# Cross attentions: scores as three products over 32 partitions, issued in turn with the products of probabilities and v

## The chip, the cores and the metric

One core of one Trainium2 chip runs the whole program. The metric is the device time of one execution in microseconds (us). TensorE (PE) multiplies, and its weight loads are listed apart as PEld; VectorE is DVE, ScalarE is ACT, GpSimd is POOL, and SyncE (SP) starts the transfers.

## The reference

Two decoder layers run over `x` of 16 x 128 x 256 (batch, sequence, width), each `x = x + block(layernorm(x))`: a state space block, a cross attention, a mixture of experts, a self attention, a second cross attention and a second mixture. The change lies in the two cross attentions alone. Both have 16 heads of 16 values; the second has masks:

```python
Q = proj(Q_input, W_q, b_q)
K = proj(K_input, W_k, b_k)
V = proj(V_input, W_v, b_v)
scale = 1.0 / jnp.sqrt(jnp.float32(D))
scores = jnp.einsum('bhqd,bhkd->bhqk', Q, K) * scale
scores = jnp.where(padding_mask[:, None, None, :], NEG, scores)
scores = scores + causal_mask
attn = jax.nn.softmax(scores, axis=-1)
ctx = jnp.einsum('bhqk,bhkd->bhqd', attn, V)
...
return ctx @ W_o.T + b_o
```

## The kernel before

`cross_attention(core, w, name, masked)` is called twice, for `x0` (no masks) and `x1` (masked). Both write tiles that the trace calls `x_...`. The stages of the program follow each other; nothing of a neighbour runs inside a cross attention.

**Slots.** One slot treats one batch and four heads (two pairs), so there are four slots to a batch (`ROWS`) and 64 in a cross attention. A slot's scores are four 128x128 squares, which fill one PSUM bank of `ps_s`. Two batches make a unit of eight slots (`US`); there are eight units. The loop body holds two units, and what does not fit it is written out before and behind.

**A step of PE.** Each engine runs `step(k, c)` for c = 0, 1, 2, ... in order. PE's step has this order before the change: the scores of slot c (four float32 products of all 128 partitions, L971, each recorded as two passes); four transposes of the probabilities of slot c-2 (L981, into `ps_t`); the products of probabilities and v of slot c-3 (four float32 products with 17 moving columns, L995, each recorded as two passes, into `ps_o`). After that, by place: the transposes of `mixed` (L1005, c%4 = 0), the output projection (L87 to L89 on `ps_p`, six passes, c%4 = 1), and for the next unit the transposes of context and x (L924, c%8 = 3, eight passes), the projections of k and q (c%8 = 5, 24 passes) and that of v (c%8 = 6, 12 passes). `product` (L84) writes a float32 product as three float32r passes of high and low parts.

**Heads apart.** A head has 16 of the 128 partitions. The product over 128 partitions is made right by eight copies of q, each zeroed outside one head: `q_all` (ACT, L1050) is multiplied by a column of `side` four times on ACT (`even_heads`, L1057) and four times on DVE (`odd_heads`, L1133) for each unit. `k_t` is one float32 tile (L1045 on ACT or L1125 on DVE).

**The other engines.** For slot c, DVE takes the maximum of the scores and subtracts it (L1194, L1196; masked: DVE adds the mask at L1188 and takes the maximum at L1191, POOL subtracts at L897), and ACT takes the exponential in place (L1076). In the same step ACT copies the transposed probabilities of slot c-2 from `ps_t` to `probs_t` (L1071), ahead of that exponential. At c%4 = 3 DVE divides a finished batch by its sums (L1177, L1178, tile `x_mixed`), ahead of the scores of its own step, and PE's next products into `ps_o` wait for that. At c%4 = 1 DVE makes the low part of the turned `mixed` (L1201, `x_mixed_lo`), behind the scores of that step, and PE's output projection waits for it.

**Waits of PE.** The scores wait for the bank of `ps_s` from two slots ago (`taken`); the transposes for the exponential of slot c-2 (`probs_ready`) and for a free `ps_t`; the products with v for the copy of slot c-3 (`probs_copied`), which ACT made in step c-1:

```python
                        pe.wait_ge(s["probs_copied"], 2 + n + 1)
                        if (c - USE) % US == 0:
                            pe.wait_ge(s["v_taken"], t + 1)
                        if r == 0:
                            pe.wait_ge(s["mixed_ready"], b + 1)
```

The self attention (L2422) comes into the reading below: its scores are products over 64 partitions (`k_t[part]`, `q_t[part]`, eight on partitions 0 to 63 and eight passes on 64 to 127), with products over 128 partitions before and behind them.

Of the kernel before, what the change touches and what calls it, by code (L numbers as in the profile page):

```python
# [7 lines left out]
ALU = mybir.AluOpType  # L8
# [8 lines left out]
P = 128  # L17
# [742 lines left out]
def cross_attention(core, w, name, masked):  # L760
# [22 lines left out]
    with ExitStack() as ctx:  # L783
# [11 lines left out]
        side = sb("side", [P, SIDES])  # L795
        b_scaled = sb("b_scaled", [P, KT])
        context = sb("context", [P, UB, DM])
        if masked:
# [8 lines left out]
        q_all = sb("q_all", [P, KT, UT])  # L807

        q = [[sb(f"q{i}_{h}", [P, KT, UT]) for h in range(SIDES)] for i in range(2)]
        k_t = [sb(f"k{i}", [P, KT, UT]) for i in range(2)]  # L810
# [12 lines left out]
        names = ("w_loaded w_high w_low side_set variance_ready scale_ready cn_loaded cn_turned cn_high "  # L823
                 "cn_low k_ready k_taken v_ready v_taken xn_ready bias_added xn_turned xn_high xn_low q_ready q_scaled "
                 "q_even q_odd scores_ready scores_taken scores_masked shift_ready probs_ready probs_turned "
# [34 lines left out]
        with nc.Block() as block:  # L860
# [45 lines left out]
            def _(pe):  # L906
# [7 lines left out]
                def turn(t, first=False):  # L914
# [3 lines left out]
                    if not first:  # L918
                        pe.wait_ge(s["v_taken"], t)
                        pe.wait_ge(s["q_scaled"], t)  # L920
# [34 lines left out]

                def step(k, c):
                    n, t, _, there = at(k, c, 0)
                    if there:

                        r, cols = c % ROWS, slice(c // ROWS % UB * SEQ, (c // ROWS % UB + 1) * SEQ)  # L960
                        i = c // US % 2
                        pe.wait_ge(taken, n + 1)
                        if c % US == 0:
                            pe.wait_ge(s["k_taken"], t + 1)
                        if c % US < ROWS:
                            pe.wait_ge(s["q_even"], ROWS * t + r + 1)
                            pe.wait_ge(s["q_odd"], ROWS * t + r + 1)
                        for m in range(KT):
                            for o in range(2):
                                j = 2 * m + o  # L970
                                last = nc.tensor.matmul(ps_s[c % 2][:, j * SEQ:(j + 1) * SEQ],  # L971
                                                        q[i][2 * r + o][:, m, cols], k_t[i][:, m, cols],
                                                        start=True, stop=True)
                        last.then_inc(s["scores_ready"], 1)
# [9 lines left out]
                    n, t, b, there = at(k, c, USE)  # L984
                    if there:

                        r, i = (c - USE) % ROWS, (c - USE) // US % 2
                        pe.wait_ge(s["probs_copied"], 2 + n + 1)
                        if (c - USE) % US == 0:
                            pe.wait_ge(s["v_taken"], t + 1)  # L990
                        if r == 0:
                            pe.wait_ge(s["mixed_ready"], b + 1)
                        for j in range(4):
                            head = SIDES * (j // 2) + 2 * r + j % 2
                            last = nc.tensor.matmul(ps_o[:, head * VW:(head + 1) * VW],  # L995
                                                    probs_t[:, (c - USE) % 2, j * SEQ:(j + 1) * SEQ],
                                                    v[:, i, (c - USE) // ROWS % UB, head, :], start=True, stop=True)
                        last.then_inc(s["heads_ready"], 1)
# [27 lines left out]
            def _(ac):  # L1026
# [5 lines left out]
                ac.wait_ge(s["side_set"], 1)  # L1032
# [8 lines left out]
                def take(t, i):  # L1041
                    if not masked:
                        ac.wait_ge(s["k_ready"], t + 1)
                        for m in range(KT):
                            last = nc.scalar.activation(k_t[i][:, m, :], ps_f[0][:, m * UT:(m + 1) * UT], ACT.Identity,  # L1045
# [3 lines left out]
                    for m in range(KT):  # L1049
                        last = nc.scalar.activation(q_all[:, m, :], ps_f[1][:, m * UT:(m + 1) * UT], ACT.Identity,  # L1050
                                                    bias=b_scaled[:, m:m + 1], scale=HD ** -0.5)
                    last.then_inc(s["q_scaled"], 1)

                def even_heads(t, i, pairs):
                    ac.wait_ge(s["q_scaled"], t + 1)
                    for r in pairs:
                        nc.scalar.activation(q[i][2 * r][:], q_all[:], ACT.Copy,  # L1057
                                             scale=side[:, 2 * r:2 * r + 1]).then_inc(s["q_even"], 1)

                def front(t):  # L1060
                    turned_high(t)
                    take(t, 0)
                    even_heads(t, 0, range(ROWS))

                def step(k, c):
# [22 lines left out]
                    for half in range(2):  # L1088
                        if ahead(c, 6 + half):
                            even_heads(t + 1, (c // US + 1) % 2, (2 * half, 2 * half + 1))  # L1090
# [4 lines left out]
            def _(dve):  # L1095
# [25 lines left out]
                def take_k(t, i):  # L1121
                    dve.wait_ge(s["k_ready"], t + 1)
# [1580 lines left out]
```

## Time and profile before

| what | us |
|---|---|
| median of 3 runs | 2234.47 (2230.86 to 2234.52) |
| the profiled execution | 2231.94 |
| its span, first to last instruction | 2230.1 |
| granted TensorE clock over the span, share of full | 0.887 |
| first to last scores product of the first cross attention | 648.3 to 853 |
| the same of the second | 1564.9 to 1784 |

Two levels of the clock occur, 1.2 and 2.4 GHz; a granted clock of 0.77 is a mean of stretches at either. A busy time of PE is the union of recorded instructions, which overlap: the start-to-start distance of neighbours, not their duration, is the price of a pass.

### The profile page before, as it was taken

To read this page: it belongs to the slowest core of one execution; us is meant where nothing else is said; L and a number is where in the kernel's file an instruction comes from. 1 tells how busy PE (TensorE), PEld (TensorE's weight loads), DVE (VectorE), ACT (ScalarE), POOL (GpSimd) and SP (SyncE) were. 2 spreads that over 40 slices of the span, in tenths; PEclk is the share of its full clock that TensorE was granted. 3 is DMA by queue.
4 is the path that set the end of the run, shared out by engine and by line. 5 is a ranking of instruction groups with operands and counts; after the bars stand their busy time and mean duration, and the time that the engine had idled before them with its cause. 6 is when DMAs were issued, how large, how long until landed. Compare 5 with 4: busy or idle time off the path is not lost. (4 is left out here: it accounts for less than half of the span.)

```text
span 2230.1 us, 34135 instructions
## 1 busy us (share of the span) xinstructions
PE 1722.9 (77%) x12269; PEld 1580.9 (71%) x12269; DVE 1560.5 (70%) x2378; ACT 1253.1 (56%) x2388; POOL 805.6 (36%) x427
## 2 busy tenths in 40 slices
PE   5465756655669997999999978996898954999980
PEld 2355545545669996889999976885888844999980
DVE  3998989989956665447767565665767654767756
ACT  4577766756535554447888633332544424888860
POOL 2988887787610000140000143442333344000005
PEclk8786868777789998999999998997999966999995
DMA  5001000001010002035666338001000016665623
GB/s 178 29 30 38 30 29 29 30 30 37 10 38 11 9 5 83 20 107 194 216 222 208 115 101 295 0 0 40 11 10 9 0 47 227 219 223 205 219 96 106
DMA packets 91799, 195.54 MB, mean 88 GB/s; under 512 B 16848, under 2 KB 66640, under 8 KB 80016
## 3 DMA queue, kind: packets, MB, share of 16 engines
q1 hardware_dynamic: 73952, 165.86, 21.7%
q0 software_dynamic: 6144, 16.79, 2.3%
q10 hardware_dynamic: 11568, 11.14, 1.5%
q8 instruction: 79, 1.29, 0.2%
q14 instruction: 56, 0.46, 0.1%
HBM read 150.37 MB, written 43.38 MB: 87 GB/s over the span
## 5 line engine op out<-in xcount | busy, mean ns | idle before, releaser
L87 PE MATMUL e_u<-e_xnt_lo,e_w_hi 128*128 128x256 f32 (+1 forms) x800 | 255.5, 319 | 32.9 <-DVE e_w_lo L2188 14.7
L384 PE MATMUL m_ps_t<-ident,m_h 128*128 128x128 f32 x512 | 102.5, 366 | 219.3 <-DVE m_h L686 189.2
L88 PE MATMUL e_a<-e_w_hi,e_hid_lo 128*128 128x256 f32 x928 | 262.8, 283 | 0.0
L87 PE MATMUL e_a<-e_w_lo,e_hid_hi 128*128 128x256 f32 x928 | 262.7, 283 | 0.0
L89 PE MATMUL e_a<-e_w_hi,e_hid_hi 128*128 128x256 f32 x928 | 262.6, 283 | 0.0
L384 PEld LDWEIGHTS m_ps_t<-ident,m_h 128*128 128x128 f32 x512 | 81.4, 188 | 232.8 <-DVE m_h L686 201.6
L88 PE MATMUL e_u<-e_xnt_hi,e_w_lo 128*128 128x256 f32 (+1 forms) x800 | 242.7, 303 | 0.0
L89 PE MATMUL e_u<-e_xnt_hi,e_w_hi 128*128 128x256 f32 (+1 forms) x800 | 242.2, 303 | 0.0
L671 DVE RECIPROCAL m_quot<-m_quot 128x512 f32<-128x512 f32 x64 | 212.8, 3331 | 27.6 <-POOL m_quot L266 27.3
L1738 DVE TENSOR_TENSOR e_hid_lo<-e_hid,e_hid_hi 128x256 fp32r<-128x256 f32 (+1 forms) x216 | 108.7, 504 | 172.9 <-ACT e_hid_hi L1554 170.7
L1547 ACT ACTIVATE e_hid<-e_u,e_b 128x256 f32<-128x256 f32 (+1 forms) x216 | 115.8, 536 | 138.6 <-PE e_u L89 136.6
L87 PEld LDWEIGHTS e_u<-e_xnt_lo,e_w_hi 128*128 128x128 f32 x800 | 154.3, 193 | 45.3 <-DVE e_w_lo L2188 19.1
L87 PEld LDWEIGHTS e_a<-e_w_lo,e_hid_hi 128*128 128x128 f32 x928 | 178.0, 192 | 3.1 <-DVE e_hid_lo L1738 0.2
L88 PEld LDWEIGHTS e_a<-e_w_hi,e_hid_lo 128*128 128x128 f32 x928 | 177.8, 192 | 2.5
L89 PEld LDWEIGHTS e_a<-e_w_hi,e_hid_hi 128*128 128x128 f32 x928 | 177.7, 192 | 0.0
L560 ACT ACTIVATE m_ps_e<-m_delta,m_half_rate 128x512 f32<-128x512 f32 x128 | 83.3, 683 | 149.5 <-DVE m_h L686 149.5
L395 PEld LDWEIGHTS m_ps_y<-ident,m_ht 128*128 128x128 f32 x1024 | 159.6, 244 | 8.4 <-issue 8.3
L395 PE MATMUL m_ps_y<-ident,m_ht 128*128 128x128 f32 x1024 | 161.3, 325 | 0.0
L89 PEld LDWEIGHTS e_u<-e_xnt_hi,e_w_hi 128*128 128x128 f32 x800 | 154.4, 193 | 5.8
L88 PEld LDWEIGHTS e_u<-e_xnt_hi,e_w_lo 128*128 128x128 f32 x800 | 154.9, 194 | 2.9
L686 DVE TENSOR_TENSOR_SCAN m_h<-m_decay,m_ps_e 128x1024 f32<-128x1024 f32 x64 | 146.3, 2286 | 2.2
L295 POOL TENSOR_TENSOR m_wb<-m_den,m_quot 128x2048 f32<-128x2048 f32 x32 | 144.9, 4528 | 2.5
(388 smaller groups left out, 4886.2 us busy)
## 6 DMA issues: line engine op xcount, KB each, us to landing
e_raw<-in_e_W SPq DMA_DIRECT2D x90, 1024.0 KB, 4.8
m_b_all<-m_rows SPq DMA_DIRECT2D x32, 512.0 KB, 3.6
regions<-zeros SPq DMA_DIRECT2D x1, 16384.0 KB, 53.3
sorted_out<-e_block_out ACTq DMA_DIRECT2D x42, 256.0 KB, 2.2
e_block_in<-regions SPq DMA_DIRECT2D x23, 256.0 KB, 3.3
e_b<-in_e_b SPq DMA_DIRECT2D x45, 128.0 KB, 5.0
sorted_in<-zeros SPq DMA_DIRECT2D x1, 4864.0 KB, 18.4
e_block_in<-sorted_in SPq DMA_DIRECT2D x19, 256.0 KB, 5.4
```

The costliest lines, as they stand in the source:

```text
L87: nc.tensor.matmul(out, lh, rl, start=first, stop=False, skip_group_check=skip)
L88: nc.tensor.matmul(out, ll, rh, start=False, stop=False, skip_group_check=skip)
L89: return nc.tensor.matmul(out, lh, rh, start=False, stop=last, skip_group_check=skip)
L295: nc.gpsimd.tensor_tensor(wb[:, at].rearrange("p k c t -> p k (c t)"), den[:, at].rearrange("p k c t -> p k (c t)"), quot[:, at].rearrange ...
L384: last = nc.tensor.transpose(ps_t[:, b // 2, left:left + P], h[:, at, k, c, b * P:(b + 1) * P], ident[:])
L395: last = nc.tensor.matmul(ps_y[:, c, b * P:(b + 1) * P], ht[:, j % 2, b, c * P:(c + 1) * P], ident[:], start=(n == 0 and b == 0), stop=(n ...
L560: last = nc.scalar.activation(ps_e[:, c, :], delta[:, g % 2, c, :], ACT.Tanh, scale=half_rate[:, c, n:n + 1])
L671: nc.vector.reciprocal(quot[:, at, c, :], quot[:, at, c, :]).then_inc(s["half_inverted"], 1)
L686: nc.vector.tensor_tensor_scan(h[:, at, k].rearrange("p c t -> p (c t)"), a, e, 0.0, ALU.mult, ALU.add).then_inc(s["state_ready"], 1)
L1547: nc.scalar.activation(hid[:, m % HID, cols], ps_u[m % UP][:, cols], ACT.Relu, bias=b_1[:, weight_set(n) % 4, f:f + 1]).then_inc(s["hid_re ...
L1738: nc.vector.tensor_tensor(hid_lo[:, m % RING, cols], hid[:, m % HID, cols], hid_hi[:, m % RING, cols].bitcast(F32), ALU.subtract).then_inc ...
```

## The change

The scores of a slot become two groups (`m` = 0, 1) of three float32r passes. q is kept as a high and a low part without a scale, not zeroed. Of k there are a high and a low part in two versions: `o` = 0 has only the even heads, multiplied by 1/4, and `o` = 1 only the odd ones, side by side. A pass then takes the 32 partitions of one pair of heads as weights (`q`, 32 x 128) and moves 256 columns (both versions of k), so one pass covers two heads. In three slots of four the four products with v of slot c-3 stand between the first five of the six score passes, and the wait for `probs_copied` stands ahead of the first score. In the fourth slot (c%4 = 3) the order is as before. `side` becomes a 128 x 2 table with 1/4 or 0; the eight masked copies of q and `q_all` go, and `q_lo`, `k_all`, `k_hi` and `k_lo` come.

```diff
@@ PE @@
+                def score(c, part):
+
+                    r, cols = c % ROWS, slice(c // ROWS % UB * SEQ, (c // ROWS % UB + 1) * SEQ)
+                    i, m, (ours, theirs) = c // US % 2, part // 3, ((0, 1), (1, 0), (0, 0))[part % 3]
+                    pair = slice(2 * r * HD, 2 * (r + 1) * HD)
+                    keys = k_t[i][theirs][pair, m * UB + c // ROWS % UB, :, :].rearrange("p o t -> p (o t)")
+                    return nc.tensor.matmul(ps_s[c % 2][:, m * 2 * SEQ:(m + 1) * 2 * SEQ], q[i][ours][pair, m, cols],
+                                            keys, start=part % 3 == 0, stop=part % 3 == 2)
...
+                    n, t, _, scoring = at(k, c, 0)
+                    old, u, b, summing = at(k, c, USE)
+                    woven = scoring and summing and (c - USE) % ROWS != 0
+                    if scoring:
                         pe.wait_ge(taken, n + 1)
                         if c % US == 0:
-                            pe.wait_ge(s["k_taken"], t + 1)
...
+                            pe.wait_ge(s["q_low"], t + 1)
+                            pe.wait_ge(s["k_high"], 2 * t + 2)
+                            pe.wait_ge(s["k_low"], 2 * t + 2)
+                    if woven:
+                        pe.wait_ge(s["probs_copied"], 2 + old + 1)
+                    if scoring:
+                        for part in range(3 * KT):
+                            last = score(c, part)
+                            if part == 3 * KT - 1:
+                                last.then_inc(s["scores_ready"], 1)
+                            if woven and part < 4:
+                                last = head_sum(c - USE, part)
+                                if part == 3:
+                                    last.then_inc(s["heads_ready"], 1)
...
@@ ACT @@
-                def even_heads(t, i, pairs):
-                    ac.wait_ge(s["q_scaled"], t + 1)
-                    for r in pairs:
-                        nc.scalar.activation(q[i][2 * r][:], q_all[:], ACT.Copy,
-                                             scale=side[:, 2 * r:2 * r + 1]).then_inc(s["q_even"], 1)
...
+                def keys_high(t, i):
+                    ac.wait_ge(s["k_taken"], t + 1)
+                    for o in range(2):
+                        nc.scalar.activation(k_t[i][0][:, :, o, :], k_all[:].rearrange("p k (b t) -> p (k b) t", t=SEQ),
+                                             ACT.Copy, scale=side[:, o:o + 1]).then_inc(s["k_high"], 1)
...
@@ DVE @@
-                def odd_heads(t, i, pairs):
...
+                def query_low(t, i):
+                    dve.wait_ge(s["q_high"], t + 1)
...
+                def keys_low(t, i, o):
+                    dve.wait_ge(s["k_high"], 2 * t + o + 1)
```

On PE, a woven slot of the first cross attention (`x_s` scores, `x_t` transposes, `x_o` products with v; `x4` stands for four alike). Before:

```order
L971 MATMUL x_s<-x_k,x_q_0 128x128
L971 MATMUL x_s<-x_k,x_q_1 128x128
L971 MATMUL x_s<-x_k,x_q_0 128x128
L971 MATMUL x_s<-x_k,x_q_1 128x128
L981 MATMUL x_t<-ident,x_shifted 128x128 x4
L995 MATMUL x_o<-x_v,x_probs_t 128x17 x4
```

After, the same slot on PE:

```order
L962 MATMUL x_s<-x_k_lo,x_q_hi 128x256
L969 MATMUL x_o<-x_v,x_probs_t 128x17
L962 MATMUL x_s<-x_k_hi,x_q_lo 128x256
L969 MATMUL x_o<-x_v,x_probs_t 128x17
L962 MATMUL x_s<-x_k_hi,x_q_hi 128x256
L969 MATMUL x_o<-x_v,x_probs_t 128x17
L962 MATMUL x_s<-x_k_lo,x_q_hi 128x256
L969 MATMUL x_o<-x_v,x_probs_t 128x17
L962 MATMUL x_s<-x_k_hi,x_q_lo 128x256
L962 MATMUL x_s<-x_k_hi,x_q_hi 128x256
L1000 MATMUL x_t<-ident,x_shifted 128x128 x4
```

The products with v have moved ahead of the transposes and between the scores, so that a pass over 32 partitions and one over 128 follow each other nine times inside the slot and its transposes; what followed the transposes now follows nothing.

On DVE, the piece behind the scores of the slot at c%8 = 5, before:

```order
L1201 TENSOR_TENSOR x_mixed_lo<-x_p,x_mixed_hi 128x256
L1184 REGISTER_ALU
L1194 TENSOR_REDUCE x_top<-x_s 128x4
L38 REGISTER_ALU
L1196 TENSOR_TENSOR x_shifted<-x_s,x_top 128x512
L1133 TENSOR_SCALAR x_q_1<-x_q_all,x_side 128x512
L1133 TENSOR_SCALAR x_q_3<-x_q_all,x_side 128x512
```

And after:

```order
L1227 TENSOR_TENSOR x_mixed_lo<-x_p,x_mixed_hi 128x256
L1149 SCALAR_TENSOR_TENSOR x_q_lo<-x_f,x_b_q,x_q_hi 128x256 x2
L1210 REGISTER_ALU
L1220 TENSOR_REDUCE x_top<-x_s 128x4
L38 REGISTER_ALU
L1222 TENSOR_TENSOR x_shifted<-x_s,x_top 128x512
L1156 SCALAR_TENSOR_TENSOR x_k_lo<-x_k_all,x_side,x_k_hi 128x4x128
```

The low part of q stands ahead of the next slot's maximum, where nothing stood; the making of `x_mixed_lo` keeps its place behind the scores of its own slot.

## Rows read from the trace of the kernel before

**Rows 1.** The page: busy time by engine (busy us, share, instructions).

```profile
PE 1722.9 (77%) x12269; PEld 1580.9 (71%) x12269; DVE 1560.5 (70%) x2378; ACT 1253.1 (56%) x2388; POOL 805.6 (36%) x427
```

**Rows 2.** Stretches: length, busy (count) of PE, PEld, DVE, ACT, POOL, PEclk, DMA, GB/s.

```profile
100.00:600.00 500.00, 310.00 (x1643) 262.55 (x1641) 466.71 (x318) 338.54 (x632) 420.76 (x126) 0.77 0.08 29
648.00:853.00 205.00, 192.75 (x1666) 188.17 (x1667) 139.45 (x273) 116.10 (x213) 8.85 (x7) 1.00 0.03 8
1565.00:1784.00 219.00, 198.42 (x1662) 192.46 (x1661) 156.00 (x283) 104.25 (x194) 76.12 (x70) 0.98 0.02 8
500.00:550.00 50.00, 28.10 (x144) 26.88 (x144) 49.49 (x33) 31.35 (x60) 39.53 (x13) 0.70 0.10 32
```

**Rows 3.** Timeline (start us, us, ...), ACT: one instruction a unit, five units apart.

```profile
681.03 0.58 ACT L1038 ACTIVATE x_cnt_hi<-x_f 128x512 fp32r<-128x512 f32 x1
...
816.85 0.58 ACT L1038 ACTIVATE x_cnt_hi<-x_f 128x512 fp32r<-128x512 f32 x1
...
1600.61 0.58 ACT L1038 ACTIVATE x_cnt_hi<-x_f 128x512 fp32r<-128x512 f32 x1
...
1746.99 0.58 ACT L1038 ACTIVATE x_cnt_hi<-x_f 128x512 fp32r<-128x512 f32 x1
```

**Rows 4.** Timeline of one slot and its followers, all engines, first cross attention.

```profile
703.25 0.47 PEld L981 LDWEIGHTS x_t<-ident,x_shifted 128*128 128x128 f32 x4
703.36 0.60 PE L981 MATMUL x_t<-ident,x_shifted 128*128 128x128 f32 x4
703.56 0.69 DVE L1194 TENSOR_REDUCE x_top<-x_s 128x4 f32<-128x512 f32 x1 [1.96 <-PE x_s L971]
703.69 0.97 PEld L995 LDWEIGHTS x_o<-x_v,x_probs_t 128*128 128x128 f32 x8
704.00 0.60 ACT L1071 ACTIVATE x_probs_t<-x_t 128x512 f32<-128x512 f32 x1 [2.06 <-PE x_t L981]
704.28 0.69 DVE L1196 TENSOR_TENSOR x_shifted<-x_s,x_top 128x512 f32<-128x512 f32 x1
704.58 0.97 PEld L971 LDWEIGHTS x_s<-x_k,x_q 128*128 128x128 f32 x8
...
705.53 0.25 DVE L1177 RECIPROCAL x_inv_sum<-x_o 128x16 f32<-128x16 f32 x1
...
705.82 0.42 DVE L1178 TENSOR_TENSOR x_mixed<-x_o,x_inv_sum 128x256 f32<-128x256 f32 x1
...
706.29 0.97 PEld L995 LDWEIGHTS x_o<-x_v,x_probs_t 128*128 128x128 f32 x8 [0.35 <-DVE x_mixed L1178]
```

**Rows 5.** Timeline of the output projection and the start of the next projections.

```profile
712.45 0.69 DVE L1196 TENSOR_TENSOR x_shifted<-x_s,x_top 128x512 f32<-128x512 f32 x1
713.06 0.41 DVE L1201 TENSOR_TENSOR x_mixed_lo<-x_p,x_mixed_hi 128x256 fp32r<-128x256 f32 x1
...
713.52 0.39 PE L87 MATMUL x_p<-x_lo,x_mixed_hi 128*128 128x256 f32 x1 [0.72 <-DVE x_mixed_lo L1201]
...
715.52 0.28 PE L88 MATMUL x_f<-x_cnt_hi,x_lo 128*128 128x256 f32 x1
...
715.64 0.28 PE L89 MATMUL x_f<-x_cnt_hi,x_hi 128*128 128x256 f32 x1
```

**Rows 6.** Timeline, self attention: from 128 partitions to 64, and back (full clock).

```profile
1428.50 0.38 PE L2412 MATMUL a_ps_x<-ident,a_xn 128*128 128x128 f32 x2
1428.81 0.37 PE L2422 MATMUL a_ps_s<-a_q_t,a_k_t 64*128 64x128 f32 x1
...
1428.81 0.29 PEld L2422 LDWEIGHTS a_ps_s<-a_q_t,a_k_t 64*128 64x128 f32 x2 [0.17 <-issue]
...
1430.02 0.50 PE L2422 MATMUL a_ps_s<-a_q_t,a_k_t 64*128 64x128 f32 x3
1430.45 0.39 PE L87 MATMUL a_ps_x<-a_lo,a_mixed_hi 128*128 128x256 f32 x1
...
1430.45 0.19 PEld L87 LDWEIGHTS a_ps_x<-a_lo,a_mixed_hi 128*128 128x128 f32 x1
1430.56 0.19 PEld L88 LDWEIGHTS a_ps_x<-a_hi,a_mixed_lo 128*128 128x128 f32 x1
```

**Rows 7.** Timeline at half clock: self attention's switch back.

```profile
1360.68 0.84 PE L2422 MATMUL a_ps_s<-a_q_t,a_k_t 64*128 64x128 f32 x3
1361.46 0.79 PE L87 MATMUL a_ps_q<-a_lo,a_xnt_hi 128*128 128x512 f32 x1
```

**Rows 8.** Timeline, first mixture: 4-partition transposes between full passes.

```profile
911.61 0.28 PE L89 MATMUL e_a<-e_w_hi,e_hid_hi 128*128 128x256 f32 x1
...
911.82 1.15 PE L1443 MATMUL e_r<-ident,e_block_out 4*128 4x4 f32 x16
...
912.77 0.20 PE L1443 MATMUL e_r<-ident,e_block_out 4*128 4x4 f32 x1
912.90 0.19 PEld L87 LDWEIGHTS e_u<-e_xnt_lo,e_w_hi 128*128 128x128 f32 x1
```

**Rows 9.** Timeline, second cross attention, where the clock fell.

```profile
1737.38 0.39 PE L87 MATMUL x_p<-x_lo,x_mixed_hi 128*128 128x256 f32 x1 [1.07 <-DVE x_mixed_lo L1201]
...
1738.20 0.42 PE L88 MATMUL x_p<-x_hi,x_mixed_lo 128*128 128x256 f32 x1
...
1738.63 1.91 PE L971 MATMUL x_s<-x_k,x_q 128*128 128x128 f32 x8
```

**Rows 10.** Groups of one line (min/median/max ns): the makers of q's copies.

```profile
L1057 ACT ACTIVATE x_q<-x_q_all,x_side x64: 703/707/723, 647.4 to 1764.1; 128x512 f32<-128x512 f32 x64
L1133 DVE TENSOR_SCALAR x_q<-x_q_all,x_side x64: 469/479/1266, 647.4 to 1763.1; 128x512 f32<-128x512 f32 x64
...
L1117 DVE TENSOR_TENSOR x_cnt_lo<-x_f,x_cnt_hi x16: 678/680/690, 640.9 to 1748.4; 128x512 fp32r<-128x512 f32 x16
```

More of the change, by code:

```diff
@@ L983, in step @@
                         last.then_inc(s["probs_turned"], 1)
[L984 to L988, printed above, removed]
+                    if summing and not woven:
+                        pe.wait_ge(s["probs_copied"], 2 + old + 1)
                         if (c - USE) % US == 0:
-                            pe.wait_ge(s["v_taken"], t + 1)
-                        if r == 0:
+                            pe.wait_ge(s["v_taken"], u + 1)
+                        if (c - USE) % ROWS == 0:
                             pe.wait_ge(s["mixed_ready"], b + 1)
                         for j in range(4):
[L994 to L997, printed above, removed]
+                            last = head_sum(c - USE, j)
                         last.then_inc(s["heads_ready"], 1)
@@ L1039, in turned_high, with take @@
                                              ACT.Copy).then_inc(s[high], 1)
-                def take(t, i):
+                def take(t, i, first=False):
                     if not masked:
                         ac.wait_ge(s["k_ready"], t + 1)
+                        if not first:
+                            ac.wait_ge(s["k_low"], 2 * t)
                         for m in range(KT):
-                            last = nc.scalar.activation(k_t[i][:, m, :], ps_f[0][:, m * UT:(m + 1) * UT], ACT.Identity,
+                            last = nc.scalar.activation(k_all[:, m, :], ps_f[0][:, m * UT:(m + 1) * UT], ACT.Identity,
                                                         bias=b_k[:, m:m + 1])
@@ L1087, in step @@
                         take(t + 1, (c // US + 1) % 2)
-                    for half in range(2):
-                        if ahead(c, 6 + half):
-                            even_heads(t + 1, (c // US + 1) % 2, (2 * half, 2 * half + 1))
+                    if ahead(c, 6):
+                        keys_high(t + 1, (c // US + 1) % 2)
                 run(ac, front, step)
@@ L1159, in front @@
                         dve.wait_ge(s["mask_ready"], 2)
-                        take_k(t, 0)
-                    odd_heads(t, 0, range(ROWS))
+                        take_k(t, True)
+                    query_low(t, 0)
+                    for o in range(2):
+                        keys_low(t, 0, o)
                     dve.wait_ge(s["ones_set"], 1)
@@ L1213, in step @@
                     if masked and ahead(c, 5):
-                        take_k(t + 1, (c // US + 1) % 2)
-                    for half in range(2):
-                        if ahead(c, 6 + half):
-                            odd_heads(t + 1, (c // US + 1) % 2, (2 * half, 2 * half + 1))
+                        take_k(t + 1)
+                    if ahead(c, 5):
+                        query_low(t + 1, (c // US + 1) % 2)
+                    for o in range(2):
+                        if ahead(c, 6 + o):
+                            keys_low(t + 1, (c // US + 1) % 2, o)
                 run(dve, front, step, chain, BODY // ROWS + (0 if masked else BODY))
@@ L2638, in constants @@
 def constants():
-    at = {"side": np.kron(np.eye(P // 16), np.ones((16, 1))).astype(np.float32)}
+    at = {"side": np.kron(np.tile(np.eye(2), (4, 1)), np.full((16, 1), 16 ** -0.5)).astype(np.float32)}
     at["e1_upper"] = np.triu(np.ones((P, P), np.float32), 1)
```

69 lines of the change are left out of this document (33 added, 36 removed).

## The prediction

> **What bounds the kernel now.** The page says little by itself: no engine is busy all the time, PE most [rows 1]. So I read the two cross attentions alone. In the first, PE is busy 192.75 of 205 us at a granted clock of 1.00, in the second 198.42 of 219 at 0.98, while DVE has 139 and 156 us [rows 2]. PE bounds both, and its distances from pass to pass are the price. A unit of eight slots takes (816.85 - 681.03)/5 = 27.16 us in the first and (1746.99 - 1600.61)/5 = 29.28 in the second [rows 3].
>
> The price of a pass at full clock is read from start to start. Eight loads of x_o take 0.97 us with 0.19 for the last (as L87's load in [rows 6]), so (0.97 - 0.19)/7 = 0.11 us each; those of x_s are alike, and four transposes come at (0.60 - 0.27)/3 = 0.11 [rows 4]. A float32r pass with 256 columns comes every 0.12 us (715.52 to 715.64) [rows 5]; I take 0.117, as six come in 0.7. The count for a unit checks this: slots 8 x (8 x 0.113 + 4 x 0.111 + 8 x 0.111) = 17.9; projections of k, q and v and of the output, 24 + 12 + 12 passes, 5.6; transposes 12 x 0.11 = 1.3; waits for x_mixed_lo 2 x 0.8 (0.72 idle and the load behind it) and one for x_mixed of 0.35 [rows 4, 5]: 26.8 of the measured 27.16. So the method works to 0.4 us.
>
> **What is removed on PE.** Two passes a slot: eight of x_s become six. That is 8 x 0.113 - 6 x 0.117 = 0.20 us, and over 128 slots 26 us. It is the whole possible gain. A pass over 32 partitions isn't in the trace of before. Its bounds are the 128-partition pass at 0.117 and the 64-partition pass at (0.50 - 0.27)/2 = 0.11 [rows 6]; I take 0.117.
>
> **What is added: the switch.** The self attention shows what PE does when the number of partitions changes. The last transpose over 128 starts at about 1428.61 (1428.50 + 0.38 - 0.27), and the first load of 64 partitions only at 1428.81, with nothing that it waited for: 0.20 us later, where the next load otherwise starts with the pass. On the way back the last pass of 64 starts at 1430.25 and the load of L87 at 1430.45, 0.20 again [rows 6]. A product then starts 0.11 behind its load: 0.307 us from pass to pass in place of 0.11. In the first mixture the step to 4 partitions costs the same, 911.61 to 911.82; the way back from a pass that moves only 4 columns costs 0.13, 912.77 to 912.90 [rows 8]. That is the nearest row to x_o, which moves 17. So PE can't load the weights of one kind while a pass of the other runs. The Trainium skill, page "TensorEngine Tiling (Array Packing)", section Tiling Modes, says that changing the tiling mode drains TensorE, while changing only the tile does not. By that rule, the trace agrees, and it speaks against this change.
>
> A woven slot alternates: score (32), two passes of x_o (128), score, and so on. One such group costs 0.307 + 0.111 + (0.127 + 0.107) = 0.65 us; four make 2.61. The slot is then: switch in 0.31, four groups 2.61, the last score 0.117, switch to the transposes 0.307, the rest of them 0.33, together 3.67 us where 2.24 stood. The slot in old order (c%4 = 3) has two switches and its scores and transposes cost 1.53.
>
> **What is added: the waits.** In a woven slot PE waits for `probs_copied` of the transposes made one step before, ahead of its first score. Before, 16 passes lay between; now none does. From the last transpose's start to the end of ACT's copy are 704.60 - 703.69 = 0.91 us [rows 4], and the handover costs 0.05 (713.47 to 713.52) [rows 5]: the first score comes at 0.96 + 0.107 = 1.07 in place of 0.31. Queued behind it are that slot's scores and with them DVE, ACT and POOL. At c%4 = 1 it is paid in full. At c%4 = 0 the fourth slot's x_o passes hide it (0.89 + 0.11), at c%4 = 2 the output projection does.
>
> That projection waits for x_mixed_lo, which DVE makes behind the scores of its own step. From the start of the last score: 0.27 to its end, a handover of 0.04 as from x_t to ACT, maximum 0.72, subtraction 0.61 [rows 4, 5], x_mixed_lo and handover 713.52 - 713.06 = 0.46: 2.10 us. The x_o passes that filled part of that now stand ahead of it. So c%4 = 1 costs 1.07 + 2.61 + 0.117 + 2.10 + 0.107 + 5 x 0.117 = 6.59. The wait for x_mixed at c%4 = 3 stays: 0.27 + 0.04 + 0.72 + 0.61 + (706.29 - 705.53) = 2.40 from the last score of the slot before; the slot ends with its x_o at 2.65, or 2.42 where the projection of v covers the wait. In the masked attention the chain to x_mixed_lo has an addition in place of the subtraction's turn, of the same length.
>
> **A unit at full clock.** c = 0 to 7: 3.60 + 6.59 + 3.67 + (2.65 + 0.89) + 3.67 + (6.59 + 2.81) + (3.67 + 1.40) + 2.42 = 38.0 us, against 27.16 and 29.28. Eight units each: 8 x (10.8 + 8.7) = 156 us more.
>
> **What is added: the clock.** PE now stands still in gaps of 0.2 us nine or ten times a slot, and 0.7 to 1.3 us at two of eight slots each way. In the masked attention a single wait of 1.07 us behind x_o passes came just before the clock fell to 1.2 GHz; eight passes of x_s then took 1.91 us, where 0.11 each would give 1.05 [rows 9]. The state space stage, whose PE is busy in parts, runs at a granted 0.77 over 500 us, and at 0.70 in its lower stretches [rows 2]. At half clock a pass costs 0.213 ((1.91 - 0.42)/7, [rows 9]), and the switch back to 128 partitions has its load about 0.35 behind the last pass (1360.68 + 0.84 - 0.42 to 1361.46) [rows 7]. The group is then 0.55 + 0.21 + 0.40 = 1.16 (the 0.40 estimated in the proportion of the other switch), the woven slot 6.6, c%4 = 1 9.7, and the unit by the same list 6.45 + 9.7 + 6.6 + 6.2 + 6.6 + 14.8 + 9.15 + 4.5 = 64 us. With a granted clock of 0.70, 40% of the time is at full clock, and a unit takes 38.0/(0.4 + 0.6 x 38/64) = 50.2 us. I choose 0.70, the lower of the state space rows, because here the gaps are in nearly every slot and the dense part (projections) is one place a unit. At 0.77 a unit would be 46.7, and at 0.85 43.3.
>
> **Other edits.** ACT loses four q copies of 0.707 a unit and gets two k versions of the same size; DVE loses four of 0.479 and gets two k low parts, at most 0.68 each by x_cnt_lo, and two q low parts of 0.41, like x_mixed_lo: +0.3 us a unit [rows 10, 5]. q_low waits for ACT and stands ahead of the next maximum on DVE, but that slot's scores end over 3 us behind the projection of q, so it is covered. DVE has some 139 of 205 us now and more room later. I count nothing.
>
> **The sum.** 8 x (50.2 - 27.16) + 8 x (50.2 - 29.28) = 184 + 167 = 352 us (rounded up). The profiled execution took 2231.94 (span 2230.1), 2.5 under the median of the runs: 2584, and for the runs **2586 us**.
>
> **Rivals.**
> - *The clock holds.* The 0.2 us gaps are too short to matter. Then +156: 2390 us. For it: the first attention never fell below 1.00 with waits of 0.72. Against: the masked one did with 1.07. Chance 0.13.
> - *The clock stays down.* Nearly all at half clock: 8 x (36.8 + 34.7) = +572, 2806 us. The dense 24 passes a unit speak against it. Chance 0.08.
> - *No switch price at 32 partitions: the scores don't act as a kind of their own.* Then only the waits count: woven slot 14 passes and four transposes, 2.03; c%4 = 1 1.07 + 1.48 + 2.10 + 0.70 = 5.35; fourth slots 2.97 and 2.04 without what follows them; unit 2.1 + 5.35 + 2.03 + 3.86 + 2.03 + 8.16 + 3.43 + 2.04 = 29.0: 8 x (1.8 - 0.3) = +12 us, 2247. Rows 6 and 8 show it from both sides of 32, so chance 0.05.
> - *Faster.* As before, and the wait for the copy is covered too, since PE's queue may be behind by then: the two passes less count alone, -26 us, 2208. It decides at a switch price under 26/1024 = 0.025 us (96 slots with ten switches, 32 with two) and waits no longer than before. Against it is every switch read above. Chance 0.04.
> - *Neighbouring scores don't overlap.* If a load of the same 32 partitions waits for the pass before it, 0.107 more for 16 neighbours a unit: +27 us, 2613. The 64-partition passes on the same partitions come at 0.11 with their loads hidden [rows 6], which speaks against it; chance 0.03. The Trainium skill, page "TensorE: Matmul & The Clock Gate", section Part 3: Packing small matmuls, says that a load overlaps running products only where the row group differs, and would give that sum; the row shows otherwise.
>
> **Chances and range.** The forecast with a granted clock of 0.6 to 0.9 in both stages has 0.67. The range takes in the full-clock case and most of the way to the low one: 2380 to 2750. Faster or slower means by over 0.2%, some 4.5 us, about what a measurement can tell here. Faster 0.04; within 0.02 (an edge of the waits-only case); slower 0.94.
>
> **What would show it.** In the trace of after: a load of 32 partitions 0.20 us behind the pass ahead of it, and the load of x_o 0.20 behind a score; a group of score and two x_o passes in 0.65 us at full clock; a PE idle of 0.7 us put down to x_probs_t, and of 1.2 to 1.4 to x_mixed_lo; PEclk in both stages near 0.7; units of 50 us. Loads that start with the pass before them, across 32 and 128 partitions, would make the prediction wrong by all of its sum; a PEclk of 1.00 by 200 us.

## The result: 1.205 times the time, and the profile after

The changed kernel takes 2691.9 us (median of 4 runs, 2690.99 to 2694.15) against 2234.47: a ratio of 1.2053 (95% interval 1.2033 to 1.2074), or 457 us more where 352 were forecast. The profiled execution has a span of 2692.3 us. Its page, the rows of busy time and of the granted clock:

```profile
span 2692.3 us, 33605 instructions
PE 2147.3 (80%) x12013; PEld 1854.8 (69%) x12013; DVE 1566.7 (58%) x2376; ACT 1235.9 (46%) x2356; POOL 804.2 (30%) x427
PE   4657565657999999798999969969988897499990
PEclk8778787777555555799999979975565555699995
```

PE has 256 passes fewer than in [rows 1] and is busy 424 us more; DVE, ACT and POOL are within 18 us of before. The two long rows of 5s in PEclk lie on the cross attentions: 5 is the lower level, 1.2 GHz. In the runs below, one of e9 (2287.2 us) and one of e10 (2408.3 us) fell into a slower state, and their medians are those of the other three. The stretches of all scores in both, as in [rows 2] (length; busy time of PE, PEld, DVE, ACT, POOL; PEclk; DMA; GB/s):

```profile
648.00:1085.00 437.00, 408.22 (x1540) 328.27 (x1541) 146.18 (x273) 103.42 (x196) 8.85 (x7) 0.55 0.01 4
1804.00:2244.00 440.00, 398.66 (x1538) 317.31 (x1538) 156.42 (x285) 101.93 (x181) 75.59 (x71) 0.58 0.01 4
```

They took 205 and 219 us and now take 437 and 440: 453 of the 457 us lie here. The clock was 1.00 and 0.98 and is 0.55 and 0.58. The instructions of [rows 3], now L1051 (start, duration):

```profile
713.55 0.60 ACT L1051 ACTIVATE x_cnt_hi<-x_f 128x512 fp32r<-128x512 f32 x1 [1.25 <-PE x_f L924]
...
1003.14 0.60 ACT L1051 ACTIVATE x_cnt_hi<-x_f 128x512 fp32r<-128x512 f32 x1 [1.34 <-PE x_f L924]
...
1870.24 0.58 ACT L1051 ACTIVATE x_cnt_hi<-x_f 128x512 fp32r<-128x512 f32 x1
...
2162.62 0.58 ACT L1051 ACTIVATE x_cnt_hi<-x_f 128x512 fp32r<-128x512 f32 x1
```

A unit takes (1003.14 - 713.55)/5 = 57.92 us and (2162.62 - 1870.24)/5 = 58.48, against 27.16 and 29.28, and 50.2 in the prediction. The price of a switch stands in the timeline of a woven slot right behind the projections, where the clock is still up (for 3.4 to 10.2 us of each unit of about 58, so such rows are few):

```profile
733.65 0.27 PE L89 MATMUL x_f<-x_xnt_hi,x_hi 128*128 128x256 f32 x1
733.85 0.18 PEld L962 LDWEIGHTS x_s<-x_k_lo,x_q_hi 32*128 32x128 f32 x1
...
734.16 0.30 PEld L969 LDWEIGHTS x_o<-x_v,x_probs_t 128*128 128x128 f32 x2
...
734.48 0.18 PEld L962 LDWEIGHTS x_s<-x_k_hi,x_q_lo 32*128 32x128 f32 x1
...
734.79 0.30 PEld L969 LDWEIGHTS x_o<-x_v,x_probs_t 128*128 128x128 f32 x2
...
735.12 0.18 PEld L962 LDWEIGHTS x_s<-x_k_hi,x_q_hi 32*128 32x128 f32 x1
```

The first load of 32 partitions comes 0.20 us behind the last full pass (733.65 to 733.85), as from 128 to 64 in [rows 6]. The group of a score and two products with v is 734.48 - 733.85 = 0.63 and 735.12 - 734.48 = 0.64 us, against 0.65 forecast and 3 x 0.11 without switches. At half clock, same view:

```profile
831.34 0.61 PE L969 MATMUL x_o<-x_v,x_probs_t 128*128 128x17 f32 x2
831.88 0.28 PEld L962 LDWEIGHTS x_s<-x_k_hi,x_q_lo 32*128 32x128 f32 x1
...
832.39 0.61 PE L969 MATMUL x_o<-x_v,x_probs_t 128*128 128x17 f32 x2
832.93 0.28 PEld L962 LDWEIGHTS x_s<-x_k_hi,x_q_hi 32*128 32x128 f32 x1
```

Here the group takes 1.05 us (1.16 forecast). PE's records reach over the switches (0.61 us from 832.39, past the next load at 832.93), so the table of busy time doesn't show them: 408 of 437 us count as busy. What PE waited for in those five units (us in all, times, longest):

```profile
PE x_p L87 <- DVE x_mixed_lo L1227: 7.9, 10, 0.8
PE x_s L962 <- issue: 6.6, 5, 1.9
PE x_s L962 <- ACT x_probs_t L1086: 3.8, 10, 0.4
PE x_o L969 <- DVE x_mixed L1204: 1.8, 3, 1.3
```

The first and the third are waits of the prediction, 0.8 and 0.4 us long where its signs said 1.2 to 1.4 and 0.7 (e10, whose clock is up for most of the time, has up to 1.4 and 0.6). The second, once a unit, 1.3 us on average and up to 1.9, was not in it. In the second attention x_o <- x_mixed is the largest, 11.0 us in 5 times. Together these waits are 20 us of 290 in the first attention and 29 of 292 in the second; how the rest divides, the experiments have to tell.

### The profile page after: what moved, and what is told of

Same layout as the page of the kernel before. It is cut to its first block and busy times, and to the rows that moved or that the text cites. A ratio compares the mean times of both kernels' runs of the same rounds, so it can differ in the third digit from the quotient of the medians.

```text
span 2692.3 us, 33605 instructions
## 1 busy us (share of the span) xinstructions
PE 2147.3 (80%) x12013; PEld 1854.8 (69%) x12013; DVE 1566.7 (58%) x2376; ACT 1235.9 (46%) x2356; POOL 804.2 (30%) x427
## 5 line engine op out<-in xcount | busy, mean ns | idle before, releaser
L1086 ACT ACTIVATE x_probs_t<-x_t 128x512 f32<-128x512 f32 x128 | 76.3, 596 | 510.1 <-PE x_t L1000 510.1
L969 PEld LDWEIGHTS x_o<-x_v,x_probs_t 128*128 128x128 f32 x1024 | 234.2, 298 | 96.1 <-issue 68.2
L969 PE MATMUL x_o<-x_v,x_probs_t 128*128 128x17 f32 x1024 | 272.4, 364 | 16.5 <-DVE x_mixed L1204 16.4
L897 POOL TENSOR_TENSOR x_shifted<-x_masked_s,x_top 128x512 f32<-128x512 f32 x64 | 67.6, 1057 | 377.0 <-DVE x_top L1217 377.0
L1220 DVE TENSOR_REDUCE x_top<-x_s 128x4 f32<-128x512 f32 x64 | 44.1, 690 | 229.7 <-PE x_s L962 229.7
L1214 DVE TENSOR_TENSOR x_masked_s<-x_s,x_mask 128x512 f32<-128x512 f32 x64 | 44.1, 689 | 224.2 <-PE x_s L962 224.2
```

The costliest lines, as they stand in the source:

```text
L897: nc.gpsimd.tensor_tensor(shifted[:, c % ROWS], masked_s[:, c % 2], top[:, c % ROWS].unsqueeze(2).to_broadcast([P, 4, SEQ]), ALU.subtract) ...
L969: return nc.tensor.matmul(ps_o[:, head * VW:(head + 1) * VW], probs_t[:, c % 2, j * SEQ:(j + 1) * SEQ], v[:, c // US % 2, c // ROWS % UB, ...
L1086: nc.scalar.activation(probs_t[:, c % 2, :], ps_t[c % 2][:], ACT.Copy).then_inc(s["probs_copied"], 1)
L1214: nc.vector.tensor_tensor(masked_s[:, c % 2], scores, mask_b, ALU.add).then_inc(s["scores_taken"], 1)
```

## The experiments

Two theories stood at first. A: the switches and waits leave PE standing still, and that brings the clock down. B: the passes over 32 partitions themselves keep it down. The expectations narrow both as the runs go on. In the table, a unit is the mean of five, and the clock is the granted clock over these five, first and second attention, from the same instructions as above. In e2, e9 and e10 the restriction to a pair of heads is left out: they mix heads and serve for their time alone. The ratio is to runs of the kernel before that were taken beside each (medians 2234.7 to 2237.8 us).

| kernel | us | ratio (95% interval) | unit, us | clock |
|---|---|---|---|---|
| before | 2234.5 | | 27.16, 29.28 | 1.00, 0.98 |
| after | 2691.9 | 1.205 (1.203 to 1.207) | 57.92, 58.48 | 0.55, 0.58 |
| e1 unwoven | 2492.9 | 1.115 (1.113 to 1.118) | 44.14, 45.30 | 0.62, 0.61 |
| e2 128 partitions | 2448.8 | 1.093 (1.088 to 1.098) | 42.33, 45.45 | 0.69, 0.67 |
| e3 more 32-partition passes | 2986.7 | 1.336 (1.332 to 1.340) | 76.74, 78.60 | 0.56, 0.55 |
| e4 before, woven | 2326.5 | 1.041 (1.034 to 1.048) | 30.70, 39.90 | 1.00, 0.71 |
| e5 keys early | 2670.4 | 1.194 (1.192 to 1.197) | 56.12, 57.06 | 0.55, 0.55 |
| e6 unwoven, keys early | 2439.5 | 1.091 (1.089 to 1.093) | 39.87, 41.81 | 0.63, 0.61 |
| e7 more 128-partition passes | 2974.6 | 1.331 (1.327 to 1.334) | 75.97, 77.83 | 0.59, 0.57 |
| e8 slots in pairs | 2372.9 | 1.061 (1.059 to 1.063) | 35.94, 36.49 | 0.64, 0.64 |
| e9 128, unwoven, keys early | 2266.4 | 1.017 (1.013 to 1.021) | 27.12, 33.62 | 1.00, 0.80 |
| e10 128, woven, keys early | 2372.1 | 1.061 (1.059 to 1.064) | 34.51, 39.44 | 0.84, 0.73 |
| e11 e7, keys early | 2919.9 | 1.306 (1.302 to 1.309) | 71.67, 74.22 | 0.60, 0.58 |
| e12 pair masks | 2298.7 | 1.031 (1.028 to 1.035) | 30.51, 34.07 | 0.84, 0.83 |

**e1: the scores together, the products with v behind the transposes.**

```diff
-                    woven = scoring and summing and (c - USE) % ROWS != 0
+                    woven = False
```

> The three products over 32 partitions stay, but no slot is woven: scores, transposes, products with v in each of the 64 slots, so two switches a slot in place of ten. My theory (a switch costs 0.20 us of load delay, and the many switches also bring the clock down): the unit at full clock is 8 x 2.42 + the projections and transposes + the old waits = 28.2 us where the same count gives 26.8 for the kernel before, so +22 us, about 2255 us, with the clock in both stages at 0.95 or more. Rival (the products over 32 partitions are dear by themselves, or let the clock fall by themselves): it stays over 2450 us with a clock under 0.8 in the stages.

2492.9 us, where my theory said 2255: the rival came out. Weaving is worth 199 of the 457 us, but 258 stay, and the clock is 0.62 though two switches a slot are left of ten. Waits of PE, five units of the first attention:

```profile
PE x_s L962 <- DVE x_k_lo L1156: 9.5, 5, 1.9
PE x_o L969 <- DVE x_mixed L1204: 6.1, 5, 1.2
```

Here the trace names the new wait that it had put down to issue: the first score of a unit needs `x_k_lo`, which DVE makes at c%8 = 7, the step before.

**e2: all 128 partitions in each score.**

```diff
-                    pair = slice(2 * r * HD, 2 * (r + 1) * HD)
+                    pair = slice(0, P)
```

> The changed kernel with one edit: each score pass takes all 128 partitions of q and k in place of a pair's 32, so no pass changes the number of partitions, and the order, the number of passes, their columns and every wait stay. It leaves the restriction to a pair of heads out, so its scores mix heads. My theory (the switches are the cause, and the clock's fall follows from them): a unit of about 29 us, 2245 to 2265 us, clock in the stages 0.95 or more. Rival (the new waits for x_probs_t and x_mixed_lo are what brings the clock down and costs the time): over 2450 us with a clock under 0.75 in the stages. If switches and waits share the fall of the clock: between, 2300 to 2450 us.

2448.8 us. With no switch left, the expectation of nearly the old time fell: the clock is 0.69 and 0.67 with waits alone (x_mixed_lo 11.1 us in 10 times, x_mixed 9.7 in 6, the first score of a unit 9.1 in 5, listed as issue and by e1 the wait for x_k_lo, and x_probs_t 4.4 in 10, of 212 us).

**e3: four more passes of 32 partitions ahead of each of the first four scores of a woven slot**, into columns of `ps_o` that nothing reads.

```diff
+                            if woven and part < 4:
+                                for _ in range(4):
+                                    filler(c)
```

> The changed kernel plus work: ahead of each of the first four scores of a woven slot stand four more passes over the same 32 partitions with 240 columns, into columns of the bank of x_o that nobody reads; 16 passes a woven slot, no further switch. Theory A (the clock fell because PE does too little between its switches and waits): with the extra passes the clock holds at 0.95 or more; a unit is then 38 + 96 x 0.11 = 48.6 us where the changed kernel has 58, so the kernel gets faster by adding work: 2692 - 8 x (9.3 + 9.9) = 2540 us. Theory B (the switches or waits as such bring the clock down, whatever stands between them): half clock stays, each pass adds 0.213: 58 + 20 = 78 us a unit, about 3020 us.

2986.7 us, clock 0.56 and 0.55. Keeping PE at work with passes of 32 partitions doesn't keep the clock.

**e4: the kernel before, with only the order changed**: four full scores, each followed by a product with v in three of four slots.

```diff
+                                if woven:
+                                    last = head_sum(c - USE, j)
```

> The kernel before with the weave alone: its four float32 products of the scores and the four products with v in turn in three of four slots, with the wait for x_probs_t ahead of the first score; no products over 32 partitions, so no switch. It prices the new order and its waits. My theory: at c%4 = 1 the copy wait adds 0.96 us and x_mixed_lo 0.89 us, twice a unit: +3.7 us a unit, +59 us, 2290 us, with a clock of 0.95 or more. Rival (the waits bring the clock down): over 2400 us.

2326.5 us (two runs, 2314.2 and 2338.8; the trace is of the second), between the 2290 of my theory and the rival's 2400. Windows of five units in each attention (columns as above):

```profile
682.00:835.51 153.51, 130.00 (x1103) 123.17 (x1102) 91.16 (x181) 76.90 (x141) 6.31 (x5) 1.00 0.03 9
1632.81:1832.33 199.52, 179.50 (x1103) 170.32 (x1102) 103.81 (x190) 72.09 (x131) 49.09 (x46) 0.71 0.02 7
```

The waits of the weave alone cost 3.5 us a unit at full clock (30.70 - 27.16). That is the price of the prediction's waits at c%4 = 1 (its 1.07 and 2.10 us), measured apart. In the masked attention the same order loses the clock and costs 10.6 us a unit.

**e5 and e6: the keys a step or two earlier**, without and with e1's edit; `keys_high` stands at c%8 = 5 and both `keys_low` at 6.

```diff
-                    if ahead(c, 6):
...
-                    for o in range(2):
-                        if ahead(c, 6 + o):
+                    if ahead(c, 6):
+                        for o in range(2):
```

> The changed kernel, but ACT makes both high parts of k at c%8 = 5 and DVE both low parts at c%8 = 6, so that the first score of a unit no longer waits for x_k_lo behind DVE's work of slot 7 (1.9 us idle a unit, which the prediction had counted at nothing). Theory A (that wait costs its own length and the clock stays low through the switches): 16 x 1.9 = 30 us less, some 2660 us, clock in the stages still under 0.62. Rival (that idle time is what brings the clock down): under 2500 us, clock over 0.8.

> No slot woven, and k's parts made early as in the run before: what is left of the change are the three products over 32 partitions with two switches a slot. Theory A (in the unwoven kernel the clock fell through the 1.9 us wait for x_k_lo and the 1.2 us wait for x_mixed, which both go): the unit comes to 28.2 us at full clock, 2250 to 2270 us, clock 0.95 or more. Rival B (passes over 32 partitions keep the clock low however few the waits are): clock under 0.75, over 2420 us.

e5: 2670.4 us. The wait for x_k_lo is worth 22 us of the 457, and the clock doesn't rise. e6: 2439.5, where the clock should have come back if waits held it down. Its only wait in five units of the first attention (in the second the same one, 6.2 us in 5 times) is

```profile
PE x_o L969 <- DVE x_mixed L1203: 2.4, 5, 0.5
```

and the windows of a stretch at full clock and the one behind it are

```profile
709.80:719.90 10.10, 9.63 (x75) 8.69 (x75) 6.92 (x15) 5.25 (x10) 0.00 (x0) 1.00 0.01 2
720.00:750.60 30.60, 30.60 (x137) 28.22 (x136) 11.90 (x22) 8.77 (x16) 1.27 (x1) 0.50 0.03 9
```

PE's records cover all 30.60 us of the second, and the clock is at its lower level for all of it, until the next projections. It fell 2.4 us behind a wait of 0.47 us, but no wait follows: waits for other engines are not what keeps it down. Left are the scores over 32 partitions and their two switches a slot.

**e9 and e10: e6 and e5 with all 128 partitions**, the pair to e6 and e5 (e2's line added to each).

> As the unwoven kernel with k's parts made early (2439 us), with one edit: each score pass takes all 128 partitions, so there is no switch. Its scores mix heads, since the restriction to a pair is left out. It tells what the 32 partitions alone cost. My theory (switches, and a clock that passes over 32 partitions don't hold up): the clock returns to 0.97 or more and only the two passes less a slot remain, 0.2 us x 128: about 2208 us. Rival (something else in the three products, the making of k's and q's parts or their waits, costs the 200 us): over 2350 us.

> The woven order and its waits, all score passes over 128 partitions (heads mixed, as before), k's parts early. It takes the 1.9 us wait for x_k_lo out of the run that gave 2449 us with a clock of 0.69. Theory A (there the clock fell through the x_k_lo wait): a unit of 29 us, 2245 to 2265 us, clock 0.95 or more. Rival (the waits for x_probs_t and x_mixed_lo are enough, at least in the masked attention, where the weave alone had a clock of 0.71): 2300 to 2420 us, with the loss in the masked attention.

e9's trace is of its shortest run, 2252.9 us. Its windows of five units in each attention, and PE's waits in the first:

```profile
679.38:815.00 135.62, 120.73 (x1023) 117.38 (x1022) 93.35 (x181) 70.65 (x131) 6.33 (x5) 1.00 0.03 10
1599.50:1767.58 168.08, 151.29 (x1022) 148.66 (x1021) 105.60 (x191) 64.46 (x121) 50.40 (x46) 0.80 0.03 8
...
PE x_p L87 <- DVE x_mixed_lo L1226: 7.5, 10, 0.9
PE x_o L969 <- DVE x_mixed L1203: 7.4, 10, 1.2
```

They stand against e6's units of 39.87 at 0.63. Order and counts are equal; only the number of partitions differs, and with it the switches. The first attention never leaves full clock, though PE stands still as much: it waits 7.5 us for x_mixed_lo and 7.4 for x_mixed, 11% of five units, where e6 has 2.4 us of waits and 80 switches, or 9% at the full-clock price of 0.2 each. 32 partitions with their switches cost 2439.5 - 2266.4 = 173 us unwoven, and 2670.4 - 2372.1 = 298 us woven (e10). e9's units are also no shorter than before (27.12 against 27.16): the two passes saved in a slot are given back to waits for x_mixed. So e9 missed the 2208 us of its expectation too. In e10 the rival came out, with a loss in both attentions: woven, the waits cost 106 us over e9 with no switch at all, and the clock is 0.84 and 0.73.

**e7 and e11: e3's extra passes over 128 partitions, beside the products with v**, without and with the keys early.

```diff
+                                for _ in range(4):
+                                    filler(c)
```

> As the run with 16 further passes a woven slot over 32 partitions (2987 us, clock 0.55 in the stages), but the further passes take all 128 partitions and stand beside the products with v; same count, same 240 columns, no further switch. Theory A (what keeps the clock up is the part of the array in use, so passes over 32 partitions count for little): the clock holds at 0.9 or more, a unit takes 38 + 1.9 + 96 x 0.11 = 50.5 us, 2692 - 8 x (7.4 + 8.0) = 2570 us, so faster than the changed kernel with 16 passes more in a slot. Rival B (the switches as such bring the clock down): half clock, about 3000 us, as with the passes over 32 partitions.

> The run with 16 further passes over 128 partitions a woven slot (2975 us, clock 0.58), with k's parts made early. There the clock held through woven slots at full speed and fell at the 1.9 us wait for x_k_lo, then stayed down. Theory A (the fall needs a stretch of idleness; passes over the whole array otherwise hold the clock, switches or not): clock 0.9 or more, unit 48.6 us, about 2550 us, faster than the changed kernel in spite of the added passes. Rival (the switches or the copy waits bring it down as well): 2900 us or more.

The clock over the units is no better, 0.59 and 0.60. But the place where it falls moved. Windows of one unit of e7, from the projections on, and then the same of the changed kernel:

```profile
757.30:770.90 13.60, 10.72 (x76) 9.21 (x74) 6.74 (x14) 5.31 (x10) 0.00 (x0) 1.00 0.00 1
770.90:832.30 61.40, 58.78 (x222) 49.76 (x223) 12.30 (x23) 8.44 (x16) 1.27 (x1) 0.50 0.02 5
```

```profile
732.80:736.20 3.40, 3.40 (x22) 2.67 (x20) 0.88 (x2) 1.17 (x3) 0.00 (x0) 1.00 0.02 5
736.20:790.80 54.60, 51.77 (x185) 41.95 (x186) 18.30 (x34) 12.18 (x23) 1.26 (x1) 0.50 0.02 5
```

e3, with the same number of passes and switches but the extra ones over 32 partitions, in the same place:

```profile
754.80:761.60 6.80, 6.80 (x48) 5.88 (x47) 1.32 (x3) 1.68 (x4) 0.00 (x0) 1.00 0.01 2
```

In this unit the changed kernel has full clock for 3.4 us of 58 and loses it inside a woven slot in which PE waited for nothing. e3 keeps it for 6.8 us. e7 keeps it for 13.6, and loses it around waits of 1.35 us (x_mixed) and 1.85 (the first score of the unit, 771.22). With the keys early (e11) it still fell at the same place of the unit, though the longest wait ahead of it was 0.60 us:

```profile
752.60:766.10 13.50, 12.90 (x90) 11.13 (x88) 6.88 (x14) 5.09 (x10) 0.00 (x0) 1.00 0.01 1
```

Other units of the changed kernel keep full clock longer, five of the second attention for 10.2 us:

```profile
1948.00:1958.10 10.10, 7.93 (x52) 6.53 (x51) 4.90 (x11) 3.77 (x7) 1.04 (x1) 1.00 0.00 1
```

Behind the projections of 14 units in each run, the first stretch at full clock lasts 3.4 or 6.8 us in e3 (nearly always with a second one of 3.4 behind the projection of v) and 10.2 or 13.7 in e7 and e11. So what follows is only this: extra passes over 128 partitions put the fall off, those over 32 did not clearly do so, neither prevented it, and once down the clock stayed down to the next projections. My theory that the x_k_lo wait was the last cause missed.

**e8: unwoven, keys early, and the scores of two slots issued in turn**, so that neighbours lie on different 32 partitions and in different banks.

```diff
+                            for slot in (c, c + 1):
+                                last = score(slot, part)
```

> A try at a version that beats the kernel before: k's parts early, no weave, and the scores of two slots issued together at even c, pass by pass in turn, since they lie on different 32 partitions and in different banks; in the self attention passes on partitions 0 to 63 and 64 to 127 run at the same time. If both groups of 32 overlap: 12 passes in the time of 6, and one pair of switches for two slots, so 0.7 us less for two slots, about 2200 us at full clock. Rival: they don't overlap, 2240 us; or the clock falls as in the unwoven kernel: over 2350 us.

2372.9 us, 67 under e6. The passes of a pair run at once, started 0.04 us apart at most, in its timeline at full clock:

```profile
714.89 0.31 PE L962 MATMUL x_s<-x_k_hi,x_q_lo 32*128 32x256 f32 x2
715.01 0.31 PE L962 MATMUL x_s<-x_k_hi,x_q_hi 32*128 32x256 f32 x2
715.13 0.31 PE L962 MATMUL x_s<-x_k_lo,x_q_hi 32*128 32x256 f32 x2
```

Two passes every 0.12 us, the price of one. But the clock stays at 0.64, and the time above 2350, as the second rival said.

**e12: scores over 128 partitions with the heads kept apart**: q in four versions, each zeroed outside one pair, scaled by a wider `side`; unwoven, keys early.

```diff
-        side = sb("side", [P, 2])
+        side = sb("side", [P, 6])
...
-                    return nc.tensor.matmul(ps_s[c % 2][:, m * 2 * SEQ:(m + 1) * 2 * SEQ], q[i][ours][pair, m, cols],
+                    return nc.tensor.matmul(ps_s[c % 2][:, m * 2 * SEQ:(m + 1) * 2 * SEQ], q[i][r][ours][:, m, cols],
```

> A version meant to beat the kernel before: three products of 256 columns as in the change, but over all 128 partitions, unwoven, no switch: q in four versions that are zero outside one pair, high and low, k in two side versions, k's parts early. PE does 6 passes for 8 a slot; ACT makes 6 masked tiles a unit for 4, DVE 6 of 0.73 us for 4 of 0.48. If DVE copes: 2208 to 2215 us. Rival (DVE's 2.5 us more a unit come onto PE's path through x_mixed and the last q_lo): 2225 to 2245 us.

2298.7 us. 393 under the changed kernel, still 3.1% over the one before. In the second attention PE waits 15.3 us for x_mixed in five units, where e9 has 11.7; DVE, which now makes eight parts of q, may be the reason. In the first attention the waits for x_mixed are not more in all than e9's 7.4 us, but fewer and longer:

```profile
PE x_o L970 <- DVE x_mixed L1216: 6.8, 6, 1.3
...
730.85 1.07 PE L970 MATMUL x_o<-x_v,x_probs_t 128*128 128x17 f32 x8 [1.31 <-DVE x_mixed L1216]
...
709.00:732.70 23.70, 21.20 (x179) 20.58 (x180) 15.76 (x32) 13.23 (x26) 1.26 (x1) 1.00 0.04 12
732.90:743.00 10.10, 10.10 (x51) 10.10 (x49) 6.24 (x11) 4.04 (x8) 0.00 (x0) 0.50 0.01 2
```

The clock falls shortly behind such a wait of 1.3 us in each of these units, and their granted clock is 0.84; in e9, with waits of at most 1.2 us, it is 1.00. That this difference decides is not shown. No version beat the kernel before, not even those that mix heads.

## Why the prediction held, and where its sum was short

- *PE bounds, and the slower sign.* Right. The units grew and all but 4 us of the loss lie in the two stages.
- *The switch.* Right: 0.20 us behind a full pass, group 0.63 to 0.64 for 0.65, at half clock 1.05 for 1.16. Inside the group the parts differ: the return behind the 17 columns of x_o, taken from the row with 4 columns at 0.13, is 0.19 (the second pass of x_o is recorded from 734.29, the next score's load from 734.48), while the second pass of x_o comes 0.13 behind the first load, where the prediction had 0.22. The Trainium skill, page "TensorEngine Tiling (Array Packing)", section Tiling Modes, says that a change of tiling mode drains TensorE; the rows of after agree, at 32 partitions too (0.20 us from the last full pass to the next load).
- *The waits of the weave.* Right in place, and in size where the clock holds: the unit with waits alone was put at 29.0 us; with the two passes a slot that e4 still has (8 x 0.20) it is 30.6, and e4's is 30.70 in the first attention. In the second, at a clock of 0.71, it is 39.90.
- *The clock.* This term of the sum was mis-sized: 0.70 was taken, 0.55 and 0.58 measured. With these the prediction's own formula gives 38.0/(0.10 + 0.90 x 38/64) = 60 us, and 38.0/(0.16 + 0.84 x 38/64) = 58 us, against 57.92 and 58.48; its 50.2 came from the 0.70. That they come so near is in part luck, two errors that offset each other: 24 groups a unit were put 0.11 us too dear at half clock, 2.6 us, and the wait for x_k_lo was left out (below). The forecast also asked for a clock of 0.6 to 0.9 in both stages, which was not met; 2691.9 lies in the range because that reaches most of the way to the rival with the clock down. The reason given for 0.70 was the gaps between passes, by the state space rows. The runs show a second one that the prediction didn't have: passes over 32 partitions hold the clock less well than those over 128 (e3 against e7 at equal switches; e6 against e9 at about an equal share of standing still, though there the switches differ too).
- *"I count nothing" for the other edits.* This step failed. It looked at q_low, which was covered, and not at k_low, which stands in the step just ahead of its use: 1.3 us a unit (6.6 and 5.8 in five; 1.9 in the unwoven e1), 22 us in all by e5.
- *"A PEclk of 1.00 by 200 us".* The rival with the clock held (2390, chance 0.13) fell: both stages lost it. The rival with the clock down for good (2806, chance 0.08) missed 2692 by 114 us, hardly more than the forecast's 106: the dense passes do raise the clock in each unit, as said, but for 3.4 to 10.2 us of about 58 only.
- *No switch price, 2247.* That rival was priced too low even had its condition held. e10 is the weave without a switch (its keys moved early) and takes 2372, with units of 34.5 and 39.4 us where 29.0 was put: with the waits the clock comes down, and I had let them cost their length alone.

By differences of runs: from the kernel before to e9 +32 us (waits for x_mixed and, in the masked attention, the clock); from 128 to 32 partitions +173 (e9 to e6); the weave +231 (e6 to e5); the late keys +22 (e5 to after). In another order the shares differ, since they meet in the clock: at 128 partitions the weave costs 106 (e9 to e10) and the late keys 77 (e10 to e2). **What stays open:** how the low clock divides between switches and 32-partition passes, woven or not. e3 against e7 shows that the partitions play a part, but no run had scores over 32 partitions without a switch, and none had switches without passes over 32.

## What to carry to other kernels

Fewer passes are no gain when they are of another kind: count each change of the number of partitions at 0.2 us at full clock, twice a slot if like work stands together and ten times if it is woven in. Before weaving work into a dense PE stage, ask what the passes behind it covered, and whether the stage can bear new waits without losing its full clock: here the weave and its waits of up to 1.2 us took the masked attention from 0.98 to 0.71 with no other change (e4). And when operands get a new form, follow each to the step that makes it, the cheap ones too.

## What the hardware showed that I had not expected

- The clock stayed at 1.2 GHz while PE's records covered 30.60 of 30.60 us (e6), in slots of six passes over 32 partitions and twelve over 128. The same slots over 128 partitions, without switches, ran at 1.00 in the first attention (e9).
- The same order held 1.00 in one attention and 0.71 in the other (e4), with x_mixed_lo waits of at most 1.2 us in both and x_probs_t waits of 0.6 against 0.9 at most. Why the first attention bore it and the second did not, no run tells.
- Two passes of 256 columns on different 32 partitions start at most 0.04 us apart, and a pair takes 0.12 us (e8).
